# GpSimd normalises the attention probabilities ahead of their transposes, the gates move into the values, and the three branches sum in one PSUM bank

## The edit

Each step's row sums are inverted by VectorE one slot after the exponentials (`invert_step`), and GpSimd multiplies the step's probabilities with them in place (`normalise_step`); TensorE's transposes now wait for GpSimd and come four slots behind the scores instead of three, with five probability buffers instead of four. The gates are multiplied into the values when these are taken from PSUM (`v1`, `vw`, `vbd`). The chosen branch's probabilities are normalised by VectorE. So all three branches accumulate in one bank, which VectorE copies once (`take_sum`); `rexp`, its three transposes, their takes, the three multiplications and the two additions are gone. The mask of a two-part step is added by one matmul on two blocks instead of two matmuls. The sigmoid is computed by Tanh. The units are put in other slots, window and query rotations on GpSimd are split over two slots, and the transposed steps that VectorE and ScalarE move are exchanged. Key copies by DMA come in another order. The diff, cut to its core:

```diff
-P_RING, T_RING = 4, 2
-T_LAG, EV_LAG = 3, 4
+P_RING, T_RING = 5, 2
+T_LAG, EV_LAG = 4, 5
...
-PV_OLD, PV_NEW = 5, 15
+PV_OLD, PV_NEW = 6, 16
...
-    return n % 2 == 0
+    return n % 2 == 1
...
-REGULAR = {0: [("kw_x1", 0)], 1: [("kw_x2", 0)], 2: [("kw_n", 0)], 3: [("rt2", -1)], 5: [("s2t", 0)], 6: [("s2", 0)],
-           7: [("out", -1)], 8: [("vw", 0)], 9: [("v1", 0)], 10: [("p2t", 0)], 11: [("rt0", 0), ("q_x1", 1)],
-           12: [("q_x2", 1)], 13: [("q_n", 1)], 14: [("k1_n", 1)], 15: [("rt1", 0)], 16: [("kv", 1)]}
-MADE = {24: ["a_xt"], 37: ["a_k"], 38: ["a_r"], 39: ["a_v"], 49: ["l_xt"], 53: ["lat0"], 54: ["lat1"], 55: ["imp"],
-        64: ["tr_q"], 65: ["tr_k"], 73: ["codes"], 75: ["gather"]}
-TOP_AT = (57, 58, 60, 61, 64, 65, 66, 68)
+REGULAR = {0: [("kw_x1", 0)], 1: [("kw_x2", 0)], 2: [("kw_n", 0)], 4: [("v1", 0)], 6: [("s2t", 0)], 7: [("out", -1), ("vw", 0)],
+           8: [("s2", 0)], 9: [("q_x1", 1)], 10: [("q_n", 1)], 11: [("q_x2", 1)], 12: [("p2t", 0)], 13: [("k1_n", 1)],
+           17: [("kv", 1)]}
+MADE = {18: ["a_xt"], 24: ["a_r"], 25: ["a_k"], 35: ["a_v"], 45: ["l_xt"], 46: ["lat0"], 48: ["lat1"], 50: ["imp"],
+        58: ["tr_q"], 59: ["tr_k"], 74: ["codes"], 76: ["gather"]}
+TOP_AT = (54, 55, 56, 58, 59, 62, 63, 64)
...
                 for a, h, qt, at, w in parts(n):
                     pe.matmul(o[:, at:at + w], qh[:, h * T + qt * 128:h * T + w], (k1h, kwh)[a][:, h * T:h * T + w],
-                              start=True, stop=False)
-                    m = pe.matmul(o[:, at + w - 128:at + w], ident_b[:], mask_b[:], start=False, stop=True)
+                              start=(at == 0), stop=False)
+                ends = [(at + w) // 128 - 1 for a, h, qt, at, w in parts(n)]
+                blocks = o[:].rearrange("p (k q) -> p k q", q=128)
+                if len(ends) == 2:
+                    m = pe.matmul(blocks[:, ends[0]:ends[1] + 1:ends[1] - ends[0], :], ident_b[:],
+                                  mask_b[:, None, :].broadcast_to([128, 2, 128]), start=False, stop=True)
+                else:
+                    m = pe.matmul(blocks[:, ends[0], :], ident_b[:], mask_b[:], start=False, stop=True)
                 m.then_inc(s_s, 1)
...
             def transpose_step(now, n):
 
                 it = now.it
-                pe.wait_ge(s_exp, it * NS + n + 1)
+                pe.wait_ge(s_norm, it * NS + n + 1)
...
-            def weighted_values(a, it, use):
+            def weighted_values(a, it):
+
                 for d in (True, False):
                     pe.wait_ge(s_ev[d], it * (NS // 2) + (a + 1) * NS // 4)
                 pe.wait_ge((s_v1, s_vw)[a], it + 1)
-                pe.wait_ge(s_part, 3 * it + use)
                 v = (v1, vw)[a]
                 for k in range(NT):
                     for h in range(HG):
                         m = pe.matmul(o_bank[32 * h:32 * h + 32, k * 128:T],
                                       v[:, k * 128 + 32 * h:k * 128 + 32 * h + 32], keys_of(a, h, k),
-                                      start=(k == 0), stop=(k == NT - 1))
-                m.then_inc(s_o, 1)
+                                      start=False, stop=(a == 1 and k == NT - 1))
+                if a == 1:
+                    m.then_inc(s_o, 1)
...
-                if n == 3 and not now.first:
-                    pe.wait_ge(s_rexp, 3 * it)
-                    turned(now, "rt2", rexp, -1)
+                if n == 4:
+                    by_tiles(now, "v1", ckb, wl_s[:, 128:256])
                 if n == PV_OLD:
                     if not now.first:
-                        weighted_values(1, it - 1, 2)
+                        weighted_values(1, it - 1)
                     chosen_scores(now)
-                if n == 6:
+                if n == 7 and not now.first:
+                    project(now, -1)
+                if n == 7:
+                    by_tiles(now, "vw", xtb, wcw_s[:, 384:512])
+                if n == 8:
                     pe.wait_ge(s_s2t, it + 1)
                     turned(now, "s2", p2t)
-                if n == 7 and not now.first:
-                    project(now, -1)
-                if n == 8:
-                    by_tiles(now, "vw", xtb, wcw_s[:, 384:512])
-                if n == 9:
-                    by_tiles(now, "v1", ckb, wl_s[:, 128:256])
-                if n == 10:
-                    pe.wait_ge(s_p2, it + 1)
+                if n == 9 and not now.last:
+                    pe.wait_ge(s_wq, 16 * (it + 2))
+                    if now.g == G - 1:
+                        pe.wait_ge(s_nqb, 16 * (now.made + 1))
+                    query_features(now, "q_x1", 1)
+                if n == 10 and not now.last:
+                    query_features(now, "q_n", 1)
+                if n == 11 and not now.last:
+                    query_features(now, "q_x2", 1)
+                if n == 12:
+                    pe.wait_ge(s_n2, it + 1)
                     turned(now, "p2t", p2)
-                if n == 11:
-                    pe.wait_ge(s_rexp, 3 * it + 1)
-                    turned(now, "rt0", rexp)
-                    if not now.last:
-                        pe.wait_ge(s_wq, 16 * (it + 2))
-                        if now.g == G - 1:
-                            pe.wait_ge(s_nqb, 16 * (now.made + 1))
-                        query_features(now, "q_x1", 1)
-                if n == 12:
+                if n == 13 and not now.last:
+                    pe.wait_ge(s_wl, 16 * (it + 2))
+                    if now.g == G - 1:
+                        pe.wait_ge(s_ckb, 16 * (now.made + 1))
+                    features(now, "k1_n", wl_s[:, 0:128], ckb[:], 1)
+                if n == 15:
                     pe.wait_ge(s_p2t, it + 1)
                     pe.wait_ge(s_vbd, it + 1)
-                    pe.matmul(o_bank[:], vbd[:], p2t[:], start=True, stop=True).then_inc(s_o, 1)
-                    if not now.last:
-                        query_features(now, "q_x2", 1)
-                if n == 13 and not now.last:
-                    query_features(now, "q_n", 1)
-                if n == 14:
-                    if not now.last:
-                        pe.wait_ge(s_wl, 16 * (it + 2))
-                        if now.g == G - 1:
-                            pe.wait_ge(s_ckb, 16 * (now.made + 1))
-                        features(now, "k1_n", wl_s[:, 0:128], ckb[:], 1)
+                    if not now.first:
+                        pe.wait_ge(s_acc, it)
+                    pe.matmul(o_bank[:], vbd[:], p2t[:], start=True, stop=False)
                 if n == PV_NEW:
-                    pe.wait_ge(s_rexp, 3 * it + 2)
-                    turned(now, "rt1", rexp)
-                    weighted_values(0, it, 1)
-                if n == 16 and not now.last:
+                    weighted_values(0, it)
...
+                for i, (a, h, qt, at, w) in enumerate(parts(n), 2 * n):
+                    r = (a * HG + h) * NT + qt
                     m = act.activation(probs[:, p + at:p + at + w], s_bank[S_BANK[n]][:, at:at + w], ACT.Exp,
                                        bias=negmax[:, r:r + 1], accum_out=lsum[:, i:i + 1])
                 m.then_inc(s_exp, 1)
...
+                    act.wait_ge(*unit_done(now, "a_r"))
+                    act.activation(m_sig[:], bank_of(now, "a_r")[:], ACT.Tanh, scale=0.5).then_inc(M["sig"], 1)
...
-                if n == 3 and not now.first:
-                    act.wait_ge(s_part, 3 * it - 1)
-                    take(now, "rt2", rt[:], s_rt, -1)
-                if n == 5:
+                if n == PV_OLD:
                     take(now, "s2t", p2t[:], s_s2t)
+                if n == 4:
+                    act.wait_ge(s_gb, now.batch + 1)
+                    take(now, "v1", v1[:], s_v1, scale=gb[:, 0:1])
                 if n == 7:
+                    take(now, "vw", vw[:], s_vw, scale=gb[:, 2:3])
+                if n == 9:
                     act.wait_ge(s_d2, it + 1)
                     act.activation(p2[:], p2[:], ACT.Exp).then_inc(s_p2, 1)
-                if n == 8:
-                    take(now, "vw", vw[:], s_vw)
-                if n == 9:
-                    take(now, "v1", v1[:], s_v1)
-                if n == 10:
+                if n == 10 and not now.last:
+                    take(now, "q_n", q_out[:, 0:T], s_qn, 1)
+                if n == 12:
                     take(now, "p2t", p2t[:], s_p2t)
-                if n == 11:
-                    take(now, "rt0", rt[:], s_rt)
                 if n == 13 and not now.last:
-                    take(now, "q_n", q_out[:, 0:T], s_qn, 1)
-                if n == 14 and not now.last:
                     take(now, "k1_n", k_out[:], s_k1n, 1)
-                if n == 15:
-                    act.wait_ge(s_part, 3 * it + 1)
-                    take(now, "rt1", rt[:], s_rt)
...
+            steps_done = pool.alloc_register("steps_done")
+            pool.reg_mov(steps_done, CUT)
+
+            def normalise_step(now, n):
+
```

(169 more changed lines are left out.)

189 lines of the change are left out of this document (80 added, 109 removed).

## The computation

```python
def _attn(q, k, v, causal):
    s = jnp.einsum('bhqd,bhkd->bhqk', q, k) * scale
    if causal:
        mask = jnp.tril(jnp.ones((Tq, Tk), dtype=bool))
        s = jnp.where(mask, s, jnp.finfo(s.dtype).min)
    return jnp.einsum('bhqk,bhkd->bhqd', jax.nn.softmax(s, axis=-1), v)
...
a1 = _attn(q, k1, v1, causal=True)
a2 = _attn(q, ks, vs, causal=False)
a3 = _attn(q, kw, vw, causal=True)
g = gate[:, :, None, None, None]
out = g[:, 0] * a1 + g[:, 1] * a2 + g[:, 2] * a3
out = out.transpose(0, 2, 1, 3).reshape(B, T, N_HEAD * V_HEAD)
return out @ w_proj
...
x = x + 0.5 * _L0_ffn_ref(_layernorm(x, axis=-1), ...)
x = x + _L0_attn_ref(_layernorm(x, axis=-1), ...)
x = x + 0.5 * _L0_ffn_ref(_layernorm(x, axis=-1), ...)
```

## The kernel as it stood

| | |
|---|---|
| time, median of 3 runs | 1827.86 us (1826.24 to 1829.44) |
| the profiled execution, its time / its span | 1828.04 us / 1826.2 us |
| mean granted TensorE clock | 0.966 |
| PE busy / PEld busy | 1672.9 us (92%) / 1092.3 us (60%) |
| DVE busy | 1313.1 us (72%) |
| ACT busy | 1033.8 us (57%) |
| POOL busy | 213.2 us (12%) |
| chain that ended last | PE 70%, DVE 17%, issue 8%, ACT 2%, SP's queue 2%, DMA 1% |

### One profiled run, no edit

The page is one execution under the profiler, slowest core; times in us unless marked ns, Lnnn a source line. Parts: engine busy times, 40 slices in busy tenths (PEclk is TensorE's granted clock), DMA queues, the critical chain, the costliest instruction groups (busy, mean ns, idle before and its releaser), DMA issues.

```text
span 1826.2 us, 34608 instructions
## 1 busy us (share of the span) xinstructions
PE 1672.9 (92%) x10784; PEld 1092.3 (60%) x10784; DVE 1313.1 (72%) x3041; ACT 1033.8 (57%) x3041; POOL 213.2 (12%) x231
## 2 busy tenths in 40 slices
PE   2699999999999999899999999999998999999975
PEld 2366665665656656566556666566665666666644
DVE  3477786777767787677867777677776678777767
ACT  2266555665546655465555655466555665565555
POOL 1111111011101111110101110110111011011101
PEclk8799999999999999899999999999999999999988
DMA  2322121222211122112222212112221211222101
GB/s 61 107 57 53 48 69 46 58 60 56 68 50 51 45 69 71 49 46 53 59 61 59 53 48 72 51 47 54 68 69 43 53 51 55 71 60 59 44 1 46
DMA packets 96999, 102.39 MB, mean 56 GB/s; under 512 B 37408, under 2 KB 55072, under 8 KB 96800
## 3 DMA queue, kind: packets, MB, share of 16 engines
q1 hardware_dynamic: 96800, 99.88, 20.8%
HBM read 27.95 MB, written 2.10 MB: 16 GB/s over the span
## 4 chain that ended last, share of the span: by engine, by line
PE 70%; DVE 17%; issue 8%; ACT 2%; SPq 2%; DMA 1%; POOL 0%; DVEq 0%; ACTq 0%; POOLq 0%
PE bank L587 25%; PE bank L602 11%; PE bank L509 8%; PE bank L613 8%; PE bank L505 4%; PE bank L499 4%; DVE negmax L1209 3%; PE bank L589 2%; DVE rexp L1232 2%; DVE probs_t L1223 2%; PE bank L623 1%; PE bank L687 1%; SPq L367 1%; PE bank L634 1%; DVE heads L1177 1%
## 5 line engine op out<-in xcount | busy, mean ns | idle before, releaser
L798 ACT ACTIVATE probs<-bank,negmax 128x256 f32<-128x256 f32 (+3 forms) x1024 | 534.2, 527 | 649.7 <-DVE negmax L1209 482.3
L587 PE MATMUL bank<-heads 96*128 96x128 f32 (+3 forms) x2048 | 720.5, 453 | 18.6 <-DMA heads<-k_out 10.1
L1209 DVE TENSOR_REDUCE negmax<-bank 128x1 f32<-128x128 f32 (+2 forms) x768 | 367.5, 507 | 294.6 <-PE bank L589 286.9
L587 PEld LDWEIGHTS bank<-heads 96*128 96x128 f32 x2048 | 329.0, 193 | 172.8 <-issue 137.4
L602 PE MATMUL bank<-ident,probs 128*128 128x128 f32 x2560 | 393.3, 277 | 12.9 <-ACT probs_t L813 12.5
L602 PEld LDWEIGHTS bank<-ident,probs 128*128 128x128 f32 x2560 | 275.2, 143 | 179.0 <-issue 117.1
L589 PE MATMUL bank<-mask_b,ident_b 128*128 128x128 bf16 x1024 | 227.7, 222 | 0.0
L942 POOL TENSOR_TENSOR heads<-heads 128x512 f32<-128x512 f32 x64 | 81.0, 1266 | 1089.6 <-DVE heads L1177 1089.6
L798 ACT ACTIVATION_READ_ACCUMULATOR probs<-bank,negmax 128x1 f32 x1024 | 204.0, 199 | 0.0
L1223 DVE COPY probs_t<-bank 128x128 f32<-128x128 f32 (+2 forms) x384 | 182.8, 504 | 2.8 <-PE bank L602 2.8
L589 PEld LDWEIGHTS bank<-mask_b,ident_b 128*128 128x128 bf16 x1024 | 100.7, 98 | 105.2 <-issue 64.7
(11 more groups left out here) (207 smaller groups left out, 1939.0 us busy)
## 6 DMA issues: line engine op xcount, KB each, us to landing
heads<-heads SPq DMA_DIRECT2D x768, 64.0 KB, 2.0
wcs_s<-in_wc SPq DMA_DIRECT2D x32, 256.0 KB, 2.9
wcw_s<-in_wc SPq DMA_DIRECT2D x32, 256.0 KB, 2.6
heads<-k_out SPq DMA_DIRECT2D x128, 64.0 KB, 2.0
ksh<-s_out SPq DMA_DIRECT2D x384, 4.0 KB, 1.8
wq_s<-in_wq SPq DMA_DIRECT2D x32, 144.0 KB, 2.4
heads<-m_ck SPq DMA_DIRECT2D x32, 128.0 KB, 2.1
x_all<-in_x SPq DMA_DIRECT2D x8, 256.0 KB, 4.1
```

Source lines behind the costliest of these rows:

```text
L587: pe.matmul(o[:, at:at + w], qh[:, h * T + qt * 128:h * T + w], (k1h, kwh)[a][:, h * T:h * T + w], start=True, stop=False)
L798: m = act.activation(probs[:, p + at:p + at + w], s_bank[S_BANK[n]][:, at:at + w], ACT.Exp, bias=negmax[:, r:r + 1], accum_out=lsum[:, i:i ...
L1209: m = dve.tensor_reduce(negmax[:, r:r + 1], src[:, at:at + w], axis=AX.X, op=ALU.max, negate=True)
```

## On the chip

Change in run time: -8.5%.

The kernel after takes 1671.5 us (median of 4 runs, 1670.1 to 1674.2), against 1827.05 us for the kernel before on the same chip: a ratio of 0.915 (95% interval 0.913 to 0.917), 156 us less. The profiled execution took 1674.2 us, its span is 1672.6 us.

What follows compares the result with a forecast made beforehand. The prediction took TensorE to bound the attention. Transposes (at most 105 us) and merged mask (30 us) save 135 us, giving 1693 us; 20 us taken off for VectorE and new waits gives 1713 us, range 1670 to 1765 us.

Steps and rivals of the forecast that it cites:

- TensorE bounds the kernel: In the attention's long stretch TensorE is busy 639.6 of 667 us, VectorE 492.6 and GpSimd 77.3 us.
- The transposes of rexp, at most 105 us: Taking 384 transposes of rexp from TensorE saves 59.8 us busy and 45.2 us idle ahead, at most 105 us.
- The merged mask, 30 us: In 384 two-part steps, merging the masks saves an estimated 0.08 us each, so 30 us.
- VectorE gives 20 us back: In batch-preparing iterations VectorE stays loaded, 20 reciprocals about replacing lost work; with new waits on normalised probabilities, 20 us lost.
- GpSimd keeps up: GpSimd's multiplications, at most 1.27 us each, 20 steps or 25 us in an iteration of about 49, should fit.
- The strongest way to a slower kernel: Longer four-engine chain comes late: 0.3 us wait at each of 640 transposed steps costs 192 us, ending at 1885 us.

## Afterwards

### Why the forecast of a faster kernel was right and its size too small

**The main cause.** TensorE bounds the attention, and the change takes from its path the transposes that turned the inverse row sums (`rexp`), and from VectorE the lumps of work that made them. Leaving out the transposes in the kernel before, with the waits ahead of them and ScalarE's copies, saved 67 us (1827.5 to 1760.6 us); leaving out VectorE's reciprocals and factors as well saved another 39 us (1748.4 to 1709.7 us, both with the next batch's units in their new slots). Together that is 106 of 156 us. The merged mask is 22.5 us, the next batch's new slots 11 to 14 us, and about 16 us are not taken apart. This split starts at the kernel before. Seen from the kernel after, the new slots of the next batch's units are a condition of the gain: with the old ones all the rest of the change saves only 39 us (1788.7 against 1827.5 us).

The time lies within the range, but 1.5 us above its lower end and 41.5 us below the forecast of 1713 us, and errors of opposite sign helped: the transposes and the mask were priced 46 us too high, VectorE's part some 59 us too low and with the wrong sign, and the slots, without which the time would have been outside the range at 1788.7 us, had no term at all. That part was luck.

**TensorE bounds the kernel.** Right. After the change it is busy 95% of the span, and a plain iteration, one that prepares nothing for the next batch, is 45.05 us of matmul time without a gap.

**The transposes of rexp, at most 105 us.** The bound held, but as a term it was too large by 38 us. The forecast added 59.8 us of busy time and 45.2 us of idle time in front of them. Four transposes hold TensorE for 0.44 us when others follow, while the busy row counts overlapping tails: the 96 blocks of four, with ScalarE's copies of them, cost 38.6 us on the chip. Transposing a constant instead, without a wait, saved 28.3 us of the 33.6 us of idle time that the row puts down to VectorE; its other 11.6 us were "issue", which waits for nothing of VectorE.

**The merged mask, 30 us.** Right in kind; with two mask matmuls put back in the kernel after it took 1694.0 us, so the term is 22.5 us. The difference of whole steps, 0.12 us, was cut to 0.08 by estimate, while the chain of waits shows 1.04 against 0.98 us.

**VectorE gives 20 us back.** This is the step that failed, and it failed in its sign. The forecast took 20 reciprocals in an iteration as about equal to the factors, products and sums that go, and gave back 20 us for stretches in which VectorE is loaded and for new waits. VectorE's busy time fell by 82 us, and the row sums are now inverted in pieces of 0.15 us between the maxima instead of in lumps. How such a lump held TensorE shows in the chain of waits of the kernel before, in a plain iteration (start us, us, what):

```profile
1665.67 0.69 DVE heads L1176
1666.37 0.60 DVE heads L1177
1666.96 0.60 DVE negmax L1209
1667.56 0.60 DVE probs_t L1223
1668.16 0.17 DVE linv L1229
...
1668.35 1.54 DVE rexp L1232
...
1669.94 0.66 PE bank L499 x4
```

Two rotation products, a maximum, a move, the reciprocal and the factors stand in a row in front of the transposes that TensorE wants. TensorE filled most of these 4.3 us with other work and stood idle 0.6 us; but the maxima behind the lump are late as well, and with them ScalarE's exponentials and moves. Taking the reciprocals and factors away saved 39 us after their transposes were already gone, and TensorE's idle time fell by 25 us, 21 of them waits of its transposes for ScalarE's moves (26.7 to 5.3 us). That the late maxima are what made these moves late is read from the fixed order and was not tried by itself. The factors, 0.49 us alone, took 1.54 us here, because GpSimd was at work. In the timeline of the same place (start us, us, engine):

```profile
1668.33 1.26 POOL L943 TENSOR_TENSOR heads<-heads 128x512 f32<-128x512 f32 x1
1668.35 1.53 DVE L1232 TENSOR_SCALAR rexp<-linv,gb 128x512 f32<-128x512 f32 x1
```

Of the 96 executions of L1232 65 took 0.49 us, with no GpSimd operation beside them; the other 31 ran into one of its rotation additions and took 0.88 to 1.54 us. 1.53 us is about the 1.26 us of GpSimd's addition and some 0.3 us behind it. The Trainium skill, SBUF — State Buffer, section "SBUF: two separate sides", says that the port pair shared by VectorE and GpSimd is an exclusive lock, and that whichever starts first, an operation of GpSimd or one of VectorE in a two-port mode or with two SBUF inputs, has it for the whole instruction; this trace agrees, with 1.53 us where 0.49 is the median.

**The place of the next batch's units.** The forecast had no term for it. In the kernel before, the new slots alone saved 14 us (1826.1 to 1811.9), but in the kernel after, the old slots cost 117 us (1671.5 to 1788.7): with them the preparation of a batch, what it adds to four plain iterations, is 30.6 us instead of 13.1, and TensorE waits 52 us for late moves of transposed probabilities, against 3 us. So the slots are part of what makes the new pipeline work, and their value depends on which kernel it is read in.

**GpSimd keeps up.** It did, but its price was wrong. The forecast bounded its multiplication of a probability tile by the 1.27 us of its 128x512 addition, 25 us in an iteration. It measured as follows in the kernel after between 113 and 1570 us, by shape (busy us, mean ns | idle before, releaser):

```profile
L973 POOL TENSOR_SCALAR probs<-probs,linv 128x512 f32<-128x512 f32 x244 | 386.4, 1584 | 63.3 <-DVE linv L1260 61.1
...
L973 POOL TENSOR_SCALAR probs<-probs,linv 128x128 f32<-128x128 f32 x243 | 151.9, 625 | 102.9 <-DVE linv L1260 99.5
```

A 512-column tile takes 1.58 us, and all of them 1115 us, 35 us in an iteration, 40% over the bound. With the multiplication left out the kernel took 1673.1 us against 1671.5: four slots of slack hid all of it. Nor was the added slot of lag needed for TensorE itself: without GpSimd's work, going back to three slots gave 1676.4 us against 1673.1, a difference within the intervals. Whether three slots would hide GpSimd's work was not tried. The strongest way to a slower kernel, waits for late probabilities at each transposed step, did not come about: TensorE's weight loads waited 16.7 us for GpSimd in all, and the time did not change without them.

The Trainium skill, GPSIMD Engine Reference, section "Engine selection", calls one-input elementwise operations on GpSimd roughly line-rate and two-input ones about twice as slow as VectorE. The two-input row here (1.27 us for 512 columns, against the 0.69 us of VectorE's products in the chain above, one input of which is in PSUM) agrees; the row with one tile as input does not, as it takes longer than the one with two, 1.58 us, and the measurement decides.

**The clock.** It was not in the forecast. Part of what a wait costs is paid after it, at a lower clock. Windows of the kernel before (length, PE, PEld, DVE, ACT, POOL busy, clock) around two places where TensorE stood idle:

```profile
552.50:555.00 2.50, 0.72 (x7) 0.48 (x6) 2.46 (x4) 0.97 (x3) 1.71 (x2) 1.00 0.34 107
555.00:557.00 2.00, 2.00 (x8) 0.94 (x7) 0.31 (x2) 1.79 (x7) 0.00 (x0) 0.59 0.39 95
...
518.00:520.50 2.50, 0.86 (x5) 0.69 (x6) 0.31 (x1) 1.02 (x4) 0.00 (x0) 1.00 0.04 13
520.50:527.50 7.00, 5.44 (x12) 2.54 (x11) 2.67 (x4) 1.86 (x4) 0.00 (x0) 0.55 0.02 5
```

In the first place TensorE waited 1.78 us for `rexp`, and behind it the clock is at 0.59 of 2.4 GHz for 2 us, that is near its lower level of 1.2 GHz; at the turn of the loop it stood idle 1.69 us, and then the clock is at 0.55 for 7 us, in which it stood idle once more for 1.56 us. The wait for `rexp` is gone after the change. The mean granted clock rose from 0.966 to 0.975. What the clock alone is worth of the 156 us was not tried. That it can be much shows where the old slots of the next batch were put back: the same 10016 matmuls were busy 1640.3 us at a mean clock of 0.945, against 1584.3 us at 0.975.

### What to carry to other kernels

Price what leaves a busy TensorE by what it holds in the chain of waits (0.44 us for four transposes, 42 us for 96 such blocks, where 38.6 were measured and the busy row has 59.8), and add only the idle time that waits for what goes (33.6 us, where 28.3 were measured). Count a lump of VectorE work in a fixed order twice: once for who waits for it, and once for the maxima and moves that stand behind it: the lump was worth 39 us here after TensorE no longer waited for it directly. An engine at 79% was free of cost here, where its results had four slots of slack, and the place of side work should be chosen again when the pipeline around it changes, since the same slots were worth 14 us in one and 117 us in the other.

### What the runs showed of the hardware that was not expected

GpSimd's multiplication of a tile by one number for each partition is slower than its addition of two tiles: 1.58 us against 1.27 us for 128x512 float32, and 0.63 us for 128x128. VectorE's factors, which read and write SBUF alone, took 1.53 us instead of 0.49 us while GpSimd added, and were slowed in each of the 31 of 96 cases in which they met one of its 128x512 additions. That price did not return when GpSimd became busy 79% of the time: VectorE's busy time is 1231.6 us with the multiplications and 1224.8 us without them, in the kernel after, where most of VectorE's work reads PSUM. Why it did not return was not tried.
